# Moving the self attention's GpSimd work to VectorE, with a shorter inverse root and a new order of items

**Trace summary.** How to read it: one execution, slowest core, us unless ns; L and a number is a source line. 1 busy time by engine, 2 the same in 40 slices (tenths; PEclk the granted TensorE clock), 3 DMA queues, 4 the chain that set the end, 5 groups by cost and what they waited for, 6 DMA issues and landing times.

```text
span 1479.5 us, 22668 instructions
## 1 busy us (share of the span) xinstructions
PE 1425.7 (96%) x8596; PEld 1116.0 (75%) x8596; DVE 753.0 (51%) x1776; ACT 487.3 (33%) x1101; POOL 199.4 (13%) x164
## 2 busy tenths in 40 slices
PE   5999999999999999999999999999999888789999
PEld 4667778777877877787778777777787666678877
DVE  5335543463345335633543364345434646877769
ACT  3115531372144115611541273135213624222110
POOL 2321100130020003200100031011000333300030
PEclk9999999999999999999999999999999998799999
DMA  6511100150021003200200141011001320113200
GB/s 214 164 50 29 33 22 1 54 150 12 0 62 28 12 1 116 89 12 3 77 22 1 46 133 36 1 54 36 12 1 40 115 87 29 58 53 119 95 19 29
DMA packets 45817, 78.33 MB, mean 53 GB/s; under 512 B 6688, under 2 KB 14912, under 8 KB 44688
## 3 DMA queue, kind: packets, MB, share of 16 engines
q1 hardware_dynamic: 44192, 72.38, 15.8%
q0 software_dynamic: 1520, 4.51, 0.9%
HBM read 71.63 MB, written 5.24 MB: 52 GB/s over the span
## 4 chain that ended last, share of the span: by engine, by line
PE 91%; DVE 4%; issue 1%; ACT 1%; DMA 1%; SPq 1%; POOL 0%; ACTq 0%; DVEq 0%
PE b_ps L1123 24%; PE b_ps L1101 24%; PE b_ps L483 9%; PE b_ps L1170 8%; PE b_ps L1139 7%; PE b_ps L1152 7%; PE b_ps L509 3%; PE b_ps L414 3%; PE b_ps L1111 2%; PE b_ps L1195 2%; DMA stage<-in_ctx 1%; PE b_ps L419 1%; ACT b_ctxT L1230 1%; PE b_ps L1163 0%; ACT t_prob L553 0%
## 5 line engine op out<-in xcount | busy, mean ns | idle before, releaser
L1123 PE MATMUL b_ps<-b_ctxT,wk 128*128 128x512 f32 x1536 | 390.0, 402 | 0.0
L1101 PE MATMUL b_ps<-wv,b_ctxT 128*128 128x512 f32 x1536 | 372.2, 401 | 11.2 <-DVE b_ctxT L1309 11.2
L1101 PEld LDWEIGHTS b_ps<-wv,b_ctxT 128*128 128x128 f32 x1536 | 288.9, 190 | 87.6 <-issue 22.4
L1123 PEld LDWEIGHTS b_ps<-b_ctxT,wk 128*128 128x128 f32 x1536 | 281.5, 188 | 86.8 <-issue 25.0
L1286 ACT COPY b_pT<-b_ps 128x512 f32<-128x512 f32 x128 | 75.0, 586 | 603.4 <-PE b_ps L1152 602.8
L1404 DVE COPY b_pT<-b_ps 128x512 f32<-128x512 f32 x128 | 88.3, 690 | 254.3 <-PE b_ps L1152 254.1
L1322 DVE COPY b_V<-b_ps 128x512 f32<-128x512 f32 x128 | 88.5, 692 | 247.3 <-PE b_ps L1101 247.3
L1280 ACT ACTIVATE b_prob<-b_prob,b_negm 128x512 f32<-128x512 f32 x256 | 182.9, 720 | 58.9 <-DVE b_negm L1425 58.9
L1419 DVE TENSOR_SCALAR_CACHE_REDUCE b_prob<-b_ps 128x512 f32<-128x512 f32 x256 | 166.5, 688 | 29.6 <-PE b_ps L1139 28.4
L1061 POOL TENSOR_TENSOR wk<-stage,wk 128x512 fp32r<-128x512 f32 x30 | 39.0, 1300 | 763.4 <-ACT wk L1238 763.4
L1152 PE MATMUL b_ps<-ident,b_prob 128*128 128x128 f32 x1024 | 133.5, 273 | 3.9 <-DVE b_pT L1404 3.6
(11 more groups left out here) (192 smaller groups left out, 1111.6 us busy)
## 6 DMA issues: line engine op xcount, KB each, us to landing
stage<-in_ctx SPq DMA_DIRECT2D x64, 256.0 KB, 2.9
b_wo<-in_Wo SPq DMA_DIRECT2D x8, 1024.0 KB, 5.7
stage<-in_Wk SPq DMA_DIRECT2D x30, 256.0 KB, 2.6
stage<-in_Wv SPq DMA_DIRECT2D x28, 256.0 KB, 3.2
b_q<-q_s SPq DMA_DIRECT2D x32, 128.0 KB, 3.1
stage<-in_self_w SPq DMA_DIRECT2D x16, 256.0 KB, 2.7
t_raw<-in_q_proj SPq DMA_DIRECT2D x16, 256.0 KB, 4.5
t_raw<-in_k_proj SPq DMA_DIRECT2D x16, 256.0 KB, 3.5
```

The costliest lines, as they stand in the source:

```text
L1101: mm = nc.tensor.matmul(ps[:, G.bank[item]], ctxT[:, a, k, n * P:(n + 1) * P], wv[:, w, k], start=m == 0, stop=m == len(terms) - 1)
L1123: mm = nc.tensor.matmul(ps[:, G.bank["k", t]], wk[:, i % 2, w, k], ctxT[:, a, k, s * BANK:(s + 1) * BANK], start=m == 0, stop=m == len(ter ...
```

**Starting point.**

- time, median of 3 runs: 1481.84 us
- the profiled execution's own time: 1481.26 us
- its span in the trace: 1479.5 us
- TensorE (PE) busy: 1425.7 us, 96%
- VectorE (DVE) busy: 753.0 us, 51%
- ScalarE (ACT) busy: 487.3 us, 33%
- GpSimd (POOL) busy: 199.4 us, 13%
- mean granted TensorE clock: 0.983 of full speed

**Reference program.**

```python
x = x + xattn(layernorm(x), ctx)        # 4 x 128 queries, 4 x 2048 context rows
h = layernorm(x)                        # self attention, 16 heads of 32
q, k, v = split(h @ qkv_w.T + qkv_b)    # each times head_mask
a = softmax(q @ k.T / sqrt(32))
x = x + (a @ v) @ fc_w.T + fc_b
h = layernorm(x)                        # experts
rw = gating(l2norm(h) @ l2norm(sim_matrix) - sigmoid(gates))   # 16 weights a token
q, k, v = sum over e of rw[e] * (h @ proj[e])                  # causal attention of width 128
x = x + sum over e of rw[e] * (ao @ o_proj[e])
```

**Modification.** Six things in one diff:

- The normalisation of `sr`, the head mask of `sv` and the output bias (new item `xf`) run on VectorE instead of GpSimd.
- The lower parts of expert weights 0, 1 and 2 run on VectorE; 13, 14 and 15 stay on GpSimd.
- The subtraction that forms a lower part becomes an item of its own behind ScalarE's copy: `xl`, `al`, `hl`, `wl`.
- The inverse root takes each column as a scalar operand: two dependent steps an iteration instead of three, one pair of instructions a column. The 16-column root of the similarity matrix keeps three.
- The gating's norms become an item `gn` ahead of the logits, and the logits' end (`gl`) is parted from the selection (`gt`).
- The lists of items are in a new order.

```diff
-TAIL_STEPS = {114: "lr0", 115: "lr1", 116: "lr2", 117: "lr3", 119: "lr4", 120: "gate", 121: "ln0 sx0", 122: "ln1", 123:
-              "sx1", 124: "ln2", 125: "sx2", 131: "sk0", 133: "sq0 tq0", 134: "sv0 sq1 const tk0", 135: "sk1"}
-TAIL = """sl00 sl01 sl02 tk1 sr00 sr01 sv1 tq1 sp00 sl03 sr02 sx3 sp01 sl10 sq3 sr03 sr10 sp02 sl11 sk3 sp03 sp10 tq3 tk3 cs sw0 sv3 sl12
-sl13 sr11 sr12 sq2 wt0 sf0 sp11 sl30 sr13 sl31 sk2 sr30 sp12 sp13 sp30 sw1 sl32 sl33 sr31 sr32 sv2 tq2 sh0 sf1 sr33 sp31 tk2 wt1
-sl20 sr20 sh1 sl21 sp32 sp33 sl22 sim sw3 wt2 gl0 sr21 sr22 gc0 y00 sf3 sl23 sp20 sp21 y01 sr23 y10 sp22 y11 sp23 sw2 sf2 y20
-sh3 wt3 sh2 y21 gl1 gc1 y30 y31 y03 wt4 y02 y13 y12 y23 wt5 wt6 y22 y33 y32"""
+TAIL_STEPS = {116: "lr0 lr1", 117: "lr2 lr3", 120: "lr4 ln0", 121: "sx0 xl0", 122: "ln1", 123: "ln2 sx1 gate xl1",
+              125: "sx2 xl2", 131: "sk0", 133: "sq0 tk0 tq0", 134: "sv0 sq1", 135: "sk1 const"}
+TAIL = """sl00 sl01 tk1 sr00 tq1 sl02 xf0 sr01 sv1 sr02 sx3 xl3 sp00 sp01 sl03 sl10 xf1 xf3 sl11 sr03 sr10 sp02 sk3 sl12 sp03 sq3 cs tq3
+xf2 tk3 sw0 al0 sl13 sr11 sp10 sr12 wl0 sq2 wt0 sf0 sp11 sv3 sl30 sl31 sr13 sk2 sr30 sh0 sp12 sp13 sp30 tq2 sw1 al1 sl32 sl33
+sr31 sr32 sv2 sf1 sp31 wt1 tk2 wl1 sr33 sl20 hl0 sp32 sp33 sl21 sim hl1 sh1 sw3 sr20 al3 gn0 wl2 wt2 sl22 sl23 gl0 gt0 sr21 gc0
+sf3 sp20 y00 sr22 sp21 sr23 y01 y10 sp22 sp23 y11 sw2 al2 wt3 sf2 y20 hl3 hl2 wl3 sh3 gn1 sh2 y21 gl1 gt1 y30 wt4 gc1 y31 y03
+wl4 y02 y13 y12 y23 y22 y33 wt5 wl5 y32 wl6 wt6"""
...
-    BY_POOL = (0, 1, 2, 13, 14, 15)
+    BY_POOL = (13, 14, 15)
...
     def pool(self, pool, X, item, sim_matrix):
...
-        elif kind == "sr":
-            u = G.unit[item[1:]]
-            pool.wait_ge(self.rinv_done, u + 1)
-            p = self.prob[u % 6]
-            nc.gpsimd.tensor_tensor(p[:], p[:], self.rinv[:, u % 4, :, None].broadcast_to([P, self.R, P]), ALU.mult
-                                    ).then_inc(self.norm_done, 1)
...
     def root(self, dve, x, y, part):
...
+        else:
+            for c in columns:
+                ins = V.tensor_scalar(near[:, c], y[:, c], y[:, c], minus[:, c], ALU.mult, ALU.mult)
+            self.step(dve, ins)
+            for c in columns:
+                ins = V.tensor_scalar(y[:, c], near[:, c], 1.5, y[:, c], ALU.add, ALU.mult)
+            self.step(dve, ins)
...
-            self.step(dve, V.tensor_tensor(near, y, y, ALU.mult))
-            self.step(dve, V.tensor_tensor(near, near, minus, ALU.mult))
-            self.step(dve, V.scalar_tensor_tensor(y, near, 1.5, y, ALU.add, ALU.mult))
...
+        elif kind == "xf":
+            b = item[1]
+            dve.wait_ge(self.bias_in, 64)
+            dve.wait_ge(self.xn_done, b + 1)
+            V.tensor_tensor(X.xs[:, b], X.xs[:, b], self.bias[:, 3], ALU.add).then_inc(self.fb_done, 1)
...
         elif kind == "sv":
...
+            V.tensor_tensor(self.v[:, (nth - 1) % 2], self.vb[:], self.hm_b[:, :, None].broadcast_to([P, self.H, self.HD]), ALU.mult
+                            ).then_inc(self.v_done, 1)
...
         elif kind == "sr":
             u = G.unit[item[1:]]
             dve.wait_ge(self.out["sl"], u + 1)
-            if u >= 4:
-                dve.wait_ge(self.norm_done, u - 3)
             V.reciprocal(self.rinv[:, u % 4], self.sums[:, u % 4]).then_inc(self.rinv_done, 1)
+            dve.wait_ge(self.rinv_done, u + 1)
+            p = self.prob[u % 6]
+            V.tensor_tensor(p[:], p[:], self.rinv[:, u % 4, :, None].broadcast_to([P, R, P]), ALU.mult).then_inc(self.norm_done, 1)
...
+        elif kind == "al":
+            product = ("sw", item[1])
+            dve.wait_ge(self.aohi_done, G.nth[product])
+            V.tensor_tensor(self.ao[:, 1], self.bank(product).rearrange("p (c q) -> p c q", c=C), self.ao[:, 0].bitcast(F32),
+                            ALU.subtract).then_inc(self.out["sw"], 1)
...
+        elif kind == "gn":
+            self.norms(dve, item)
         elif kind == "gl":
+            self.gate_logits(dve, item)
+        elif kind == "gt":
             self.gating(dve, item)
...
-        elif kind == "wt" and item[1] not in self.BY_POOL:
+        elif kind == "wl" and item[1] not in self.BY_POOL:
```

More of the change, by code:

```diff
@@ L86 @@
 Cross = namedtuple("Cross", "xs k_psum pv_done v_psum stats_done chunk_lo")
-NO_BANK = ("ln", "lr", "gate", "gc", "const", "cs", "sr", "wt", "ee", "en")
-TAIL_STEPS = {114: "lr0", 115: "lr1", 116: "lr2", 117: "lr3", 119: "lr4", 120: "gate", 121: "ln0 sx0", 122: "ln1", 123:
-              "sx1", 124: "ln2", 125: "sx2", 131: "sk0", 133: "sq0 tq0", 134: "sv0 sq1 const tk0", 135: "sk1"}
-TAIL = """sl00 sl01 sl02 tk1 sr00 sr01 sv1 tq1 sp00 sl03 sr02 sx3 sp01 sl10 sq3 sr03 sr10 sp02 sl11 sk3 sp03 sp10 tq3 tk3 cs sw0 sv3 sl12
-sl13 sr11 sr12 sq2 wt0 sf0 sp11 sl30 sr13 sl31 sk2 sr30 sp12 sp13 sp30 sw1 sl32 sl33 sr31 sr32 sv2 tq2 sh0 sf1 sr33 sp31 tk2 wt1
-sl20 sr20 sh1 sl21 sp32 sp33 sl22 sim sw3 wt2 gl0 sr21 sr22 gc0 y00 sf3 sl23 sp20 sp21 y01 sr23 y10 sp22 y11 sp23 sw2 sf2 y20
-sh3 wt3 sh2 y21 gl1 gc1 y30 y31 y03 wt4 y02 y13 y12 y23 wt5 wt6 y22 y33 y32"""
+NO_BANK = ("ln", "lr", "gate", "xf", "xl", "al", "hl", "wl", "gn", "gt", "gc", "const", "cs", "sr", "wt", "ee", "en")
+TAIL_STEPS = {116: "lr0 lr1", 117: "lr2 lr3", 120: "lr4 ln0", 121: "sx0 xl0", 122: "ln1", 123: "ln2 sx1 gate xl1",
[5 more added lines that the diff above has]
+wl4 y02 y13 y12 y23 y22 y33 wt5 wl5 y32 wl6 wt6"""
 def items_of(names):
@@ L100, in items_of @@
         kind = name.rstrip("0123456789")
-        items.append((kind,) + tuple(int(d) for d in name[len(kind):]))
+        number = name[len(kind):]
+        items.append((kind, int(number)) if kind in ("wt", "wl") else (kind,) + tuple(int(d) for d in number))
     return items
@@ L153, in place @@
                 place_one(y)
+        ends = {"sx": "xl", "sw": "al", "sh": "hl"}
         at = {x: n for n, x in enumerate(self.rest)}
+        at.update({x: at[ends[x[0]], x[1]] for x in self.rest if x[0] in ends})
         def place_one(x):
@@ L215, in experts @@
         rest = []
[L216 to L219, removed]
+        follow = {(4, 0): "wt7", (4, 1): "wl7", (5, 0): "wt8", (5, 1): "wl8", (6, 0): "wt9", (6, 1): "wl9", (7, 0): "wt10",
+                  (7, 1): "wl10", (8, 0): "wt11", (8, 1): "wl11 eq0 eq1", (8, 3): "es", (9, 0): "wt12", (9, 1): "wl12 ee", (9, 3): "en",
+                  (10, 0): "wt13", (10, 1): "wl13 ep", (11, 0): "wt14", (11, 1): f"wl14 ea{SELF_ORDER[0]}",
+                  (11, 2): f"ea{SELF_ORDER[1]}", (11, 3): f"ea{SELF_ORDER[2]}"}
         for m in range(4, 12):
             for n, b in enumerate(SELF_ORDER):
-                rest += [("y", m, b)] + follow.get((m, n), [])
+                rest += [("y", m, b)] + items_of(follow.get((m, n), ""))
         outs = [("eo", m, b, e) for m in range(12, 16) for pair in (SELF_ORDER[:2], SELF_ORDER[2:]) for e in range(EG) for b in pair]
         for n, x in enumerate(outs):
-            rest += [x] + [("ea", SELF_ORDER[3])] * (n == 1) + [("wt", 15)] * (n == 2)
+            rest += [x] + items_of({1: f"ea{SELF_ORDER[3]}", 2: "wt15 wl15"}.get(n, ""))
         return rest
@@ L360, in pool @@
         nc, G, kind = self.nc, self.G, item[0]
[L361 to L374, removed]
-        elif kind == "sr":
-            u = G.unit[item[1:]]
-            pool.wait_ge(self.rinv_done, u + 1)
-            p = self.prob[u % 6]
-            nc.gpsimd.tensor_tensor(p[:], p[:], self.rinv[:, u % 4, :, None].broadcast_to([P, self.R, P]), ALU.mult
-                                    ).then_inc(self.norm_done, 1)
-        elif kind == "const":
+        if kind == "const":
             pool.wait_ge(X.pv_done, 2 * G.TOTAL)
@@ L390, in pool @@
                                     pattern=[[-1, P]], channel_multiplier=1).then_inc(self.const_done, 1)
-        elif kind == "wt" and item[1] in self.BY_POOL:
+        elif kind == "wl" and item[1] in self.BY_POOL:
             m = item[1]
@@ L604, in root, with wide_root @@
     def root(self, dve, x, y, part):
-        V, E = self.nc.vector, x.shape[-1]
[L607 to L612, removed]
+        V, columns = self.nc.vector, [slice(n, n + 1) for n in range(x.shape[-1])]
+        bits, near, minus = self.bits, self.near, self.minus
+        if part == 0:
+            V.tensor_scalar(minus[:, :len(columns)], x, -0.5, None, ALU.mult)
+            self.step(dve, V.tensor_scalar(bits[:, :len(columns)], x.bitcast(I32), 1, None, ALU.logical_shift_right))
+            self.step(dve, V.tensor_scalar(y.bitcast(I32), bits[:, :len(columns)], -1, 0x5F3759DF, ALU.mult, ALU.add))
+        else:
[5 more added lines that the diff above has]
+            self.step(dve, ins)
+    def wide_root(self, dve, x, y):
+        V, E = self.nc.vector, x.shape[-1]
+        near, minus = self.near[:, :E], self.minus[:, :E]
+        self.root(dve, x, y, 0)
+        for _ in range(3):
             self.step(dve, V.tensor_tensor(near, y, y, ALU.mult))
@@ L642, in vector @@
```

(51 more changed lines are left out.)

**Outcome.** Change in run time: -0.25%.

| | before | after |
|---|---|---|
| median of 8 runs each | 1481.78 us | 1478.39 us |
| ratio to before, 95% interval | | 0.9975, 0.9965 to 0.9985 |
| span of the profiled execution | 1479.5 us | 1477.1 us |
| VectorE busy in all | 753.0 us | 770.6 us |
| GpSimd busy in all | 199.4 us | 159.7 us |

What follows compares the result with a forecast made beforehand. Bound: the expert products' start, not TensorE's pace, from 1150 to 1310 us. Gains of 13.6, 7 and 3 us, 24 in all, less 12 for half the added work, leave 12, some 8 reaching the end: 1474 us, range 1460 to 1488.

Steps and rivals of the forecast that it cites:

- What bounds the stretch: Between about 1150 and 1310 us TensorE sets no pace; what counts is how much earlier the expert products can run.
- The waits of TensorE for GpSimd's normalisation: TensorE's transposes of the weights wait 13.6 us for GpSimd's normalisation, 1.04 us each time; all of it goes.
- The holding: VectorE's small steps, held while GpSimd works, run freely: about 4.3 us plus 2.7 us, 7 us in all.
- fifteen steps of 339 ns: VectorE steps taking 339 ns where a neighbour takes 160 ns, held by GpSimd: 15 x 0.18 = 2.7 us.
- The shorter root: Inverse root loses one of three dependent steps per iteration, about 0.2 us; three iterations, five single roots: 3 us.
- The added 23 us on VectorE: 16 normalisations, 4 masks, 4 biases (16 us) and three lower parts (7 us); about half lands on the path.
- The new order, a filler of idle time: Between 1150 and 1310 us the new order can fill some of VectorE's idle time; no size given.
- its other side: VectorE becomes the one limit of this stretch, its net work comes through almost whole: 1491 us; chance of slower 0.23.
- 13 us of net work: VectorE's net gain of work in the stretch: 23 - 7 - 3 = 13 us.

**Why the prediction was right in its direction and wrong in its size.**

**The main cause.** The parts of the change pull against each other, and the new order of items is what made it faster, with a smaller part from the split items and the root; moving the work from GpSimd to VectorE made it slower. Four kernels with the same split items and the same root show it, as ratios to the kernel before:

| | old order | new order |
|---|---|---|
| work on GpSimd | 0.9986 (0.9976 to 0.9995) | 0.9958 (0.9944 to 0.9973) |
| work on VectorE | 1.0065 (1.005 to 1.008) | 0.9975 (0.9965 to 0.9985): the change |

In microseconds of 1481: the split items and the root gain 2.1; the new order gains 4.1 more with GpSimd; the move then gives back 2.5 to 3. In the old order the move alone costs 0.0079 x 1481 = 11.7 us, and the new order takes most of that away. By the intervals each difference between two kernels of the table is good to some 2.6 us either way, so the cost in the new order is the less certain one. In the traces the expert products run without a break from 1303.38 us with GpSimd, whose traced execution was the fastest of its four, and from 1309.48 and 1309.56 us with VectorE.

The chain of waits, the work that ended last followed back to what released it, shows what the move did. Between 1200 and 1310 us its pieces add up to 43.6 us of VectorE, 45.4 us of TensorE and 2.1 us of GpSimd before the change; to 57.7, 28.3 and none after it; and to 33.9, 57.8 and 4.4 us in the new order with the work on GpSimd.

**What bounds the stretch: half right.** The prediction said that TensorE sets no pace between 1150 and 1310 us and that the end depends on when the expert products can run. The second holds: the unbroken products began 2.46 us earlier and the span shrank by 2.4 us. The first is too strong: TensorE was idle for about a fifth of the time, but its products were the largest part of the chain of waits before the change, 45.4 of the 110 us.

**The waits of TensorE for GpSimd's normalisation, 13.6 us, taken as gone: the step that failed most.** They were 14.6 us for VectorE's normalisation after the change. A wait ends with the last thing that was missing. GpSimd's 1.04 us was only the last link of a chain that begins with maximum, exponential and reciprocal on VectorE and ScalarE, and taking 0.35 us from that link while loading VectorE further left the sum of the waits as it was. With the normalisation left out of the changed kernel altogether, the transposes still waited 11.5 us, for VectorE's reciprocal. The trace before had shown it: GpSimd's sixteen normalisations themselves waited 47.3 us for that reciprocal, and only two of them stood on the chain of waits between 1200 and 1310 us:

```profile
1242.45 1.05 POOL t_prob L379
...
1281.65 1.04 POOL t_prob L379
```

So at most 2.1 us of GpSimd's normalisation could be taken from this chain, and not 13.6.

**The holding, 7 us taken as gained: the mechanism was right, the gain was outweighed.** The 7 us were one step held for 4.49 us and one for 2.86 us, both on the chain of waits; the prediction's fifteen steps of 339 ns were a mean with that one in it. In the stretch where GpSimd lost its work no step is held after the change: a two-element step that had a mean of 2330 ns takes 168 ns. But in the old order the move cost 11.7 us with this gain in it, and the kernel with GpSimd and the new order has a step held for 4.5 us and is the faster one. Both held steps of the trace before end with GpSimd's subtraction to within 0.02 us. That agrees with the Trainium skill's page "SBUF — State Buffer", section "Who interferes with whom": a VectorE instruction in a two-port mode, or one with two inputs in SBUF beside a GpSimd instruction that reads SBUF, contends with GpSimd for a shared port pair, and the second to start waits for the whole of the first.

**The shorter root, 3 us: mis-sized.** The prediction took one of the three dependent steps, about 0.2 us an iteration, as saved. In the timelines the two new steps take 0.56 us an iteration (1235.39 to 1235.95 us), the three old ones took 0.58 us (1237.71 to 1238.29 us). Over 15 iterations that is 0.3 us. The roots with two columns became longer, 0.86 us an iteration (1269.53 to 1270.39 us) against 0.59 (1274.49 to 1275.08 us). What the new form brings is that on one element it isn't held: with the old order and the work still on GpSimd, the rows behind one of the roots were ready 0.3 us after GpSimd's subtraction instead of 2.2 us. Root and split items together brought 2.1 us.

**The added 23 us on VectorE, of which half was to reach the end: borne out for the normalisation.** The normalisation took 692 ns and a weight's lower part 2286 ns, so 16 + 4 + 4 operations and three lower parts make 16.6 + 6.9 = 23.5 us. Leaving the normalisation out (11.1 us) shortened the changed kernel by 5.6 us, give or take 2.9. The whole move, with what it takes away, cost 11.7 us in the old order and 2.5 to 3 us in the new one. The Trainium skill's page "VectorE: DVE Perf Modes", section "The TRN2 errata — SBUF-src ops pay a fixed extra latency per instruction", has 691 and 2291 ns for fp32 additions of two tensors of 512 and 2048 elements; the trace agrees to within 5 ns.

**The new order, a filler of idle time in the prediction: left out of its sum.** It has no term there, and it is worth 4.1 us with GpSimd's work left there and (1.0065 - 0.9975) x 1481 = 13 us with it on VectorE. With the old order the changed kernel took 1490.02 us, about the 1491 us that the prediction named for its other side, where VectorE becomes the one limit of the stretch. (Its 13 us of net work, if all came through, would have given 1495.) That the direction came out right is owed to the new order, for which the prediction gave no gain, and not to the waits for which it did; to that extent it was luck. With the old order the same move made the kernel slower.

**What stays open.** In the old order with the work on VectorE a part of the loss lies on TensorE's clock: the last output projection took 5.47 us, from 1308 us on at a granted clock of 0.50, where it took 3.02 us before the change. How much of the other differences comes that way was not parted from VectorE's time. Why VectorE's time is worth half of itself, and not all or little of it, was not shown either; VectorE's share of the chain of waits in the changed kernel, 57.7 of 110 us, would fit. Whether the order would gain still more if it were made anew for GpSimd's timing wasn't tried, nor was it measured how much of the 2.1 us belongs to the split items rather than to the root.

**What to carry to other kernels.**

Before moving work off a slow engine, ask what the engine that takes it is short of: here GpSimd's 1.04 us cost less than VectorE's 0.69 us, because VectorE stood on the chain and GpSimd, with 2.1 of its 16.6 us of normalisations, mostly did not. A wait on an engine is not a saving until what comes before that engine is earlier too. When a change moves work and reorders it at once, the two have to be run apart; here one hid a loss of the other.

**What was not expected of the hardware.**

- Each scalar operand read from a tensor added about 60 ns to a VectorE step on one element: 153 ns with constants alone (`t_minus`), 214 ns with one such operand, 273 ns with two. So three steps of 0.58 us an iteration became two of 0.56 us.
- The same subtraction of 128x2048 took 2286 ns on VectorE in the changed kernel and 4558 ns on GpSimd in the new order with the work put back; the multiplication of 128x512, 692 and 1042 ns.
- Steps on one element with a single tensor input ran at their usual 0.27 and 0.21 us during GpSimd's subtraction, while a step on two elements, with constants alone, was held for 4.5 us, and one on 512 elements, with scalar operands, took 1.44 us instead of 0.55.
